# Splitting the last row tile's columns at 384 instead of 512 in a graph-layer kernel, with full-height gathers

### Which function is being tuned?

```python
def _laplacian(A):
    d = jnp.sum(A, axis=-1)
    dinv = 1.0 / jnp.sqrt(d)
    return A * dinv[:, None] * dinv[None, :]
...
S = _laplacian(A)
S = _poly(S, theta)            # I + t0*S + t1*S@S, t = sigmoid(theta)
S = _laplacian(S)
rank = jnp.argsort(jnp.argsort(-S, axis=-1), axis=-1)
mask = jnp.where(rank < k, jnp.float32(1.0), jnp.float32(0.0))
S = S * mask
x = S @ x
return x @ W.T + b
...
h = jnp.maximum(_layernorm(x, axis=-1), 0.0)
x = x + _L0_gnn_ref(h, adj, L0_gnn_theta, L0_gnn_W, L0_gnn_b, 4)
```

### What was edited?

The split moves from column 512 to 384 (`DENSE = 3 * P`). TensorE's chunks for the last tile are now 512, 458, 256 and 128 columns wide instead of 512, 330, 384 and 128. Match-and-replace runs over 384 columns and the dense part has three blocks of 128 instead of four. The list of the four largest values is written beside four preset `ABSENT` values, which are written earlier, and both are read through one strided view, so the memset between the list and match-and-replace is gone. The last four gathers run over 128 rows instead of 74.

```diff
-    DENSE = 4 * P
-    CH_LAST = [(N - 512, N, 0, 0), (DENSE, N - 512, 0, 512), (0, 3 * P, 0, 1024), (3 * P, DENSE, 1, 0)]
-    CHOSEN = [range(0, 2), range(2, 4)]
+    DENSE = 3 * P
+    CH_LAST = [(N - 512, N, 0, 0), (DENSE, N - 512, 0, 512), (0, 2 * P, 0, 1024), (2 * P, DENSE, 1, 0)]
+    CHOSEN = [range(0, 2), range(2, 3)]
...
-        last_lists = prod_flat[0:LAST, 4 * N + DENSE:4 * N + DENSE + 72]
+        last_lists = prod_flat[0:LAST, 4 * N + DENSE:4 * N + DENSE + 88]
...
+        last_top, four = last_lists[:, 72:80], last_lists[:, 72:88].rearrange("p (i j) -> p i j", j=8)[:, :, 0:KEEP]
...
-            sp.dma_start(g_nodes[:, 0:4, :], g_dram[0:DENSE, :].rearrange("(k p) f -> p k f", p=P)).then_inc(g_loaded, 16)
+            sp.dma_start(g_nodes[:, 0:3, :], g_dram[0:DENSE, :].rearrange("(k p) f -> p k f", p=P)).then_inc(g_loaded, 16)
...
             pool.wait_ge(index_ready, NT)
-            gather(0, LAST)
+            gather(0, P)
...
             v.max(far_tops[:, 0:8], V[0:LAST, CH_LAST[0][0]:N]).then_inc(top_ready, 1)
+            v.memset(last_lists[:, 80:80 + KEEP], ABSENT).then_inc(top_ready, 1)
             scale_last(1)
...
-            v.max(tops[:, 0:8], V[0:LAST, 0:3 * P]).then_inc(top_ready, 1)
+            v.max(tops[:, 0:8], V[0:LAST, 0:2 * P]).then_inc(top_ready, 1)
             scale_last(3)
             dve.wait_ge(slot_freed, r + 5)
-            v.max(tops[:, 8:16], V[0:LAST, 3 * P:DENSE]).then_inc(top_ready, 1)
-            dve.wait_ge(top_ready, r + 5)
-            v.max(top[0:LAST, :], tops).then_inc(top_ready, 1)
+            v.max(tops[:, 8:16], V[0:LAST, 2 * P:DENSE]).then_inc(top_ready, 1)
             dve.wait_ge(top_ready, r + 6)
-            v.memset(top[0:LAST, KEEP:8], ABSENT).then_inc(top_ready, 1)
+            v.max(last_top, tops).then_inc(top_ready, 1)
             dve.wait_ge(top_ready, r + 7)
-            v.match_replace(replaced, top[0:LAST, :], V[0:LAST, 0:DENSE], ABSENT).then_inc(V_ready, 1)
+            v.match_replace(replaced, four, V[0:LAST, 0:DENSE], ABSENT).then_inc(V_ready, 1)
...
-            v.match_replace(found, top[0:LAST, :], tops, ABSENT).then_inc(far_found, 1)
+            v.match_replace(found, four, tops, ABSENT).then_inc(far_found, 1)
...
-                                    start=(k == 0), stop=(k == 3))
+                                    start=(k == 0), stop=(k == 2))
```

More of the change, by code:

```diff
@@ L957, in _ @@
             v.max(far_tops[:, 8:16], V[0:LAST, DENSE:CH_LAST[1][1]]).then_inc(top_ready, 1)
-            dve.wait_ge(top_ready, r + 2)
+            dve.wait_ge(top_ready, r + 3)
             v.max(tops[:, 16:24], far_tops).then_inc(top_ready, 1)
-            dve.wait_ge(top_ready, r + 3)
+            dve.wait_ge(top_ready, r + 4)
             v.max_index(index[0:LAST, 0, :], tops[:, 16:24], V[0:LAST, DENSE:N]).then_inc(far_index, 1)
```

### What does the profiler show before the change?

How to read it: one execution, slowest core, us unless ns; L and a number is a source line. 1 busy time by engine, 2 the same in 40 slices (tenths; PEclk the granted TensorE clock), 3 DMA queues, 4 the chain that set the end, 5 groups by cost and what they waited for, 6 DMA issues and landing times.

```text
span 238.9 us, 3420 instructions
## 1 busy us (share of the span) xinstructions
PE 233.4 (98%) x1197; PEld 199.4 (83%) x1197; DVE 190.5 (80%) x319; ACT 90.7 (38%) x192; POOL 70.0 (29%) x75
## 2 busy tenths in 40 slices
PE   6999999999999999999999999999999999999994
PEld 6888888878898889889889888988988988887894
DVE  1597979999935979969879979979978997929755
ACT  3796795295518026043426226225122522020000
POOL 3000005610022700000000770563267066261671
PEclk9999999999999999999999999999999999999999
DMA  5989804553992832999357202101000000000120
GB/s 187 420 310 313 184 23 130 144 115 111 340 343 82 240 122 92 279 259 321 79 171 184 35 22 74 19 16 38 0 22 16 7 11 22 11 16 5 25 65 9
DMA packets 23959, 29.04 MB, mean 122 GB/s; under 512 B 14931, under 2 KB 19346, under 8 KB 23946
## 3 DMA queue, kind: packets, MB, share of 16 engines
q1 hardware_dynamic: 22298, 27.14, 38.1%
q0 software_dynamic: 1648, 1.74, 3.0%
HBM read 28.16 MB, written 0.71 MB: 121 GB/s over the span
## 4 chain that ended last, share of the span: by engine, by line
PE 82%; DVE 9%; DMA 4%; issue 2%; ACT 1%; SPq 1%; DVEq 0%
PE U L1031 24%; PE U L1032 24%; PE U L1033 24%; DMA prod<-in_adj_dram 2%; PE U L1027 2%; PE U L1026 2%; DMA row_stage<-in_adj_dram 2%; DVE A_lo L673 1%; PE T L1005 1%; DVE V L722 1%; DVE L_hi L704 1%; DVE L_lo L701 1%; PE U L1039 1%; DVE A_lo L677 1%; PE U L1105 1%
## 5 line engine op out<-in xcount | busy, mean ns | idle before, releaser
L1031 PE MATMUL U<-A_hi,L_lo 128*128 128x512 f32 (+5 forms) x331 | 119.9, 363 | 0.3 <-ACT prod L567 0.3
L1033 PE MATMUL U<-A_hi,L_hi 128*128 128x512 f32 (+5 forms) x331 | 119.7, 362 | 0.0
L1032 PE MATMUL U<-A_lo,L_hi 128*128 128x512 f32 (+5 forms) x331 | 119.6, 362 | 0.0
L1031 PEld LDWEIGHTS U<-A_hi,L_lo 128*128 128x128 f32 (+1 forms) x331 | 60.8, 184 | 10.5 <-ACT prod L567 0.6
L1032 PEld LDWEIGHTS U<-A_lo,L_hi 128*128 128x128 f32 (+1 forms) x331 | 60.6, 183 | 9.8
L1033 PEld LDWEIGHTS U<-A_hi,L_hi 128*128 128x128 f32 (+1 forms) x331 | 60.5, 183 | 9.9
L460 POOL DMA_INDIRECT scrap<-g_scratch,scrap x24 | 28.5, 1186 | 84.7 <-DVE scrap L905 77.9
L505 ACT ACTIVATE LT<-LT,s 128x128 f32<-128x128 f32 x80 | 24.3, 389 | 36.1 <-DVE LT L722 36.1
L460 POOL DMA_INDIRECT h<-g_scratch,scrap x20 | 23.5, 1173 | 14.5 <-DVE scrap L905 9.6
L567 ACT ACTIVATE prod<-U 128x1354 f32<-128x1354 f32 (+1 forms) x10 | 12.9, 1294 | 38.0 <-PE U L1027 26.0
L826 DVE CUSTOM_DVE_ANT_0 prod<-prod,vec_bc 128x1354 f32<-128x1354 f32 (+1 forms) x15 | 23.4, 1557 | 1.9 <-DMA prod<-in_adj_dram 1.2
(11 more groups left out here) (153 smaller groups left out, 195.0 us busy)
## 6 DMA issues: line engine op xcount, KB each, us to landing
prod<-in_adj_dram SPq DMA_DIRECT2D x19, 677.0 KB, 5.1
row_stage<-in_adj_dram SPq DMA_DIRECT2D x32, 160.0 KB, 4.6
vec_bc<-vec_scratch SPq DMA_DIRECT2D x3, 677.0 KB, 3.8
row_stage<-in_adj_dram SPq DMA_DIRECT2D x2, 677.0 KB, 5.1
V<-in_adj_dram SPq DMA_DIRECT2D x2, 677.0 KB
prod<-in_adj_dram SPq DMA_DIRECT2D x2, 338.5 KB
row_stage<-in_adj_dram SPq DMA_DIRECT2D x32, 16.0 KB
scrap<-g_scratch,scrap POOLq DMA_INDIRECT x24, 2.4
```

What stands on the lines that cost most here:

```text
L1031: mm.matmul(o, lo, A_hi[:, k, c0:c1], start=(k == 0), stop=False)
L1032: mm.matmul(o, hi, A_lo[:, k, c0:c1], start=False, stop=False)
L1033: return mm.matmul(o, hi, A_hi[:, k, c0:c1], start=False, stop=False)
```

### How long did it take before?

| what | value |
|---|---|
| median of 3 runs | 240.49 us (240.35 to 240.79) |
| the profiled execution | 240.68 us, span 238.9 us |
| PE busy | 233.4 us, 98% of the span |
| DVE busy | 190.5 us, 80% |
| ACT busy | 90.7 us, 38% |
| POOL busy | 70.0 us, 29% |
| chain that ended last | PE 82%, DVE 9%, DMA 4% |
| gathers of 128 rows (L460), most | 0.94 to 0.95 us each, one begins 1.25 us after another |
| gathers of 128 rows, the longest | 1.7 to 2.2 us; the one at 214.06 us took 2.04 us |
| value load before match-and-replace (L978) | begins at 233.14 us, 0.09 us |
| search of 842 far columns (L961) | 1.02 us, from 225.79 us |
| maximum over 384 columns (L969) | 0.56 us |

### What was predicted before the run?

TensorE was taken to bound the span until near 232.1 us, then VectorE's serial chain; savings of 0.09, 0.12 and 0.13 us summed to 0.34 us, giving 240.2 us, a gain of 0.3 us, range 239.7 to 240.8.

### Faster or slower?

About level: a run takes 0.21% less time than it did.

| what | before | after |
|---|---|---|
| median of 22 runs each, side by side | 240.57 us | 240.16 us |
| ratio, 95% interval | | 0.9979 [0.9973, 0.9986] |
| the profiled execution's span | 238.9 us | 238.4 us |
| PE busy | 233.4 us | 233.1 us |
| POOL busy | 70.0 us | 68.0 us |

The kernel became faster by about 0.2%: 0.41 us between the medians, 0.34 to 0.65 us by the interval of the ratio. The predicted time of 240.2 us came out within 0.05 us.

The account below looks back on a forecast made before the run.

Parts of the forecast that it names:

- the sum: VectorE's serial chain at the kernel's end: memset 0.09, match-and-replace 0.12 and masks 0.13 us, together 0.34 us off.
- VectorE's chain, not TensorE's columns, is what shrinks: After TensorE's work near 232.1 us, VectorE's serial chain sets the end and loses 0.34 us; TensorE's column sum stays the same.
- Match-and-replace, foreseen to fall by 0.12 us: In VectorE's last chain: 0.67 us over 512 columns, to save 0.12 us at 384, where a maximum took 0.56.
- The two masks, foreseen to fall by 0.13 us: In VectorE's last chain: 0.76 us together; the second shrinks from 256 to 128 columns, saving about 0.13 us.
- The memset, foreseen at 0.09 us: In VectorE's last chain: without it the value load, beginning at 233.14, follows the list directly, 0.09 us less.
- Pacing of TensorE: TensorE's chunks of other widths: same columns in sum, perhaps 0.1 us lost or won.
- the far columns' indices come later and the gathers just fit: Last tile: far chunk 1.9 us later, plus 0.4; 128-row gathers from 229.6, fourth landing near 235.7, its term near 235.9.
- the last gather might be stretched to 2 us and turn the result: Last GpSimd gather at about 2 us would land near 236.8, hold the fourth term and give 241.1 us; chance of slower 0.11.
- the rival's condition: What would stretch the last gather to about 2 us, as the one at 214.06 was; chance of slower 0.11.
- within 0.2%: Whole kernel: gain of 0.3 us below the 0.48 us bound; chance 0.65, against faster 0.24 and slower 0.11.

### Why was the prediction right, and where it was off?

The main cause: the serial chain on VectorE behind the last column chunk set the end of the kernel, and it became 0.39 us shorter (from 4.39 to 4.00 us between the start of the last chunk's scaling and the start of the last add, a stretch called the tail here). The narrower dense part gives 0.26 us of it and the missing memset 0.12 us, measured each alone (tails of 4.13 us with the columns alone, 4.27 us with the memset alone gone). TensorE gave 0.05 us back, since chunks of 458 and 256 columns took 12.73 us with the last one where 330 and 384 had taken 12.68. The net is 0.34 us; the medians differ by 0.41 us and the ratio of 0.9979 [0.9973, 0.9986] stands for 0.34 to 0.65 us. What the time shows above 0.34 us isn't traced to the change. Executions of one program differ by more than that ahead of the tail: the kernel before took 240.35 to 241.63 us, and with 128-row gathers in it one execution reached its last chunk 0.61 us later than another of the kernel before, with the same tail. Why the kernel before had more such slow executions than the changed one stays open.

The forecast of 0.34 us meets the traced net of 0.34 us partly by luck: the chain gave 0.05 us more than the sum, and the chunk widths took 0.05 us away.

Point by point:

- That VectorE's chain, not TensorE's columns, is what shrinks: right.
- Match-and-replace, foreseen to fall by 0.12 us: it fell from 0.67 to 0.54 us. The two masks, foreseen to fall by 0.13 us: from 0.76 to 0.62 us. Both were priced well by rows of other widths on the same engine. The Trainium skill's page "VectorE: DVE Perf Modes", section "The TRN2 errata — SBUF-src ops pay a fixed extra latency per instruction", has an fp32 `tensor_tensor` add over N columns cost (N + 151) / 0.96 ns; an estimate by that page's slope is 0.13 us for 128 columns. The two operations here are others than that add, and agree: 0.14 us less for the masks, 0.13 us less for match-and-replace.
- The memset, foreseen at 0.09 us: it was 0.12 us, the term that was mis-sized most (0.03 us). The sum let the value load take the memset's start, 0.25 us behind the maximum's; in the changed kernel it begins 0.22 us behind it. The whole sum was thus 0.34 us for a chain that shrank by 0.39.
- Pacing of TensorE, left open at 0.1 us either way: 0.05 us lost.
- That the far columns' indices come later and the gathers just fit: right. They were to begin at 229.6 us and the fourth to land near 235.7. They began at 229.4 us instead of 227.3, the fourth at 233.2, landing near 235.6 us, about 0.2 us ahead of the fourth term at about 235.8. The margin is thin: the second of the four landed 2.8 us after its start, and at that figure the fourth would by estimate have landed at 236.0 us and held its term by 0.2 us. That the gathers fit rests on their full height: with the changed kernel's gathers put back to 74 rows, one took 1.34 us and 3.2 to 3.5 us to landing, the third and fourth term waited 0.78 and 1.26 us, and the kernel took 242.18 us, 0.64% more than before. The same 128-row gathers in the kernel before left its tail at 4.39 us. So they are no gain but a condition of it.
- That the last gather might be stretched to 2 us and turn the result: it did not happen, all four took 0.95 us. The gather that took 2.04 us in the kernel before (second line) began under an operation of VectorE with two operands in SBUF (first line):

```profile
213.71 1.57 DVE L892 TENSOR_TENSOR V<-prod,vec_bc 128x1354 f32<-128x1354 f32 x1 [4.19 <-ACT prod L567]
```

```profile
214.06 2.04 POOL L460 DMA_INDIRECT scrap<-g_scratch,scrap  x1 [0.30 <-issue]
```

  It ended 0.82 us after that operation. In each of the seven traces of this case a gather met this operation: it began 0.30 to 1.08 us into the operation, took between 2.08 and 1.31 us accordingly, and ended 0.81 to 0.83 us behind it. Each other 128-row gather of over 1.1 us likewise began under an operation of 1280 or 1354 columns with two SBUF operands, while gathers under VectorE's one-input operations of the same length kept to 0.94 to 0.97 us, as here in the kernel before:

```profile
135.41 1.56 DVE L905 FIND_INDEX8 scrap<-scrap,V 128x8 uint32<-128x1354 f32 x1
```

```profile
135.55 0.95 POOL L460 DMA_INDIRECT scrap<-g_scratch,scrap  x1 [0.31 <-issue]
```

  So the rival's condition is a long two-operand operation on VectorE where a gather begins. The last four have only short ones beside them (the longest 0.42 us, the first mask). The Trainium skill's page "SBUF — State Buffer", section "SBUF: two separate sides", says that a VectorE operation with two SBUF inputs and a GpSimd operation that reads SBUF exclude one another for a whole instruction. The long gathers are in line with that; no run moved the VectorE operation away to test it.
- The chances favoured "within 0.2%" at 0.65, and the ratio came out at 0.21% faster, with an interval that holds the bound. The gain that the traces show, 0.34 us, lies below the bound of 0.48 us as forecast; what put the ratio past it is the part that isn't traced to the change.

The transposes and products beside the terms stay off the path, by less than before. TensorE's and ScalarE's timeline of the changed kernel:

```profile
231.88 2.89 PE L1039 MATMUL U<-ident 128*128 128x128 f32 x24
234.61 0.36 PE L1146 MATMUL T<-ident,V 74*128 74x74 f32 x3
235.00 0.42 ACT L626 ACTIVATE LT<-T 128x148 f32<-128x148 f32 x2 [21.54 <-PE T L1146]
235.35 0.61 PE L1153 MATMUL U<-row_stage,LT 128*74 128x64 f32 x6 [0.38 <-ACT LT L626]
```

The products end at 235.96 us by the modelled ends of the matmuls, 0.13 us ahead of the last add; in the kernel before it was 236.17 against 236.55 us. The transposes began at about 234.6 us in both kernels (234.68 and 234.61), though the first mask was done 0.33 us earlier in the changed one: in TensorE's program they stand behind matmuls on `ident` that only keep TensorE busy (L1039 in the first line, the same 2.89 us in both kernels). A further cut of VectorE's chain would meet this path, and the landing of the fourth gather, after 0.1 to 0.2 us, by estimate from these margins.

### What carries over to other kernels?

Where work moves from a late, serial part to an early, overlapped one, price both: what leaves the end of the chain, and whether the early part, which now starts later, still arrives. Here the first gave 0.39 us and the second would have cost 1.9 us (a tail of 5.86 instead of 4.00 us with 74-row gathers), if the gathers had not been made cheaper at the same time. Compare such small changes by intervals within one execution, which repeated to about 0.01 us here, while medians moved by 0.1 us and more.

### What did the runs show of the hardware?

An indirect gather of fp32 rows of 256 bytes took GpSimd 1.34 us for 74 rows, 0.90 us for 80 and 0.95 us for 128, and landed 3.1 to 3.5 us after its start for 74 rows, but mostly 2.3 to 2.4 us, at most 2.8, for 80 and 128. It paid here to gather rows that nobody needs, up to a count that divides by 16 as 80 and 128 do. The gathers' DMA queue in the profiles' tables, first before, then after, then with 80 rows, shows 32 packets less for each of the four gathers, at 128 rows for more bytes:

```profile
q0 software_dynamic: 1648, 1.74, 3.0%
```

```profile
q0 software_dynamic: 1520, 1.79, 3.0%
```

```profile
q0 software_dynamic: 1520, 1.74, 3.5%
```

A 128-row gather that began under a VectorE operation of 1280 or 1354 columns with two operands in SBUF took 1.14 to 2.23 us and ended 0.80 to 0.91 us after that operation, ten times in each of the seven traces.

The Trainium skill's page "DMA: Bandwidth & Descriptors", section "Why a DMA increments its semaphore by 16 and not by 1", says that the descriptor generator spreads a transfer over the largest number of engines, up to 16, that divides the slowest dimension of both sides. The order of 74, 80 and 128 rows agrees with that; on how many engines the 74 rows ran isn't shown here, other counts that don't divide by 16 weren't tried, and a smaller divisor such as 4 or 8 would sort the three counts as well.
